# Value crossings of two groups in one set of four transfers, and the first token sums and the turned token weights one slot later

**Trace summary.** How to read it: one execution, slowest core, us unless ns; L and a number is a source line. 1 busy time by engine, 2 the same in 40 slices (tenths; PEclk the granted TensorE clock), 3 DMA queues, 4 the chain that set the end, 5 groups by cost and what they waited for, 6 DMA issues and landing times.

```text
span 426.3 us, 13657 instructions; the slowest of 8 cores (422.4 to 426.3 us)
## 1 busy us (share of the span) xinstructions
PE 412.0 (97%) x4828; PEld 364.2 (85%) x4828; DVE 360.9 (85%) x818; ACT 298.8 (70%) x1342; POOL 303.4 (71%) x581
## 2 busy tenths in 40 slices
PE   8889999999999999999999999999999999999975
PEld 7767899989989889989998899889899889688764
DVE  3988898998899888988989898998889888767756
ACT  4953877687677667766876776786678666777771
POOL 4924877877877787788768777877877786567732
PEclk9999999999999999999999999999999999999979
DMA  7436677667766776676676677666766654655553
GB/s 183 139 83 142 128 196 179 169 152 189 185 170 151 185 176 160 168 185 152 170 187 168 153 184 181 179 146 188 185 163 162 156 138 109 155 139 144 146 136 125
DMA packets 106997, 68.28 MB, mean 160 GB/s; under 512 B 73905, under 2 KB 90546, under 8 KB 106930
## 3 DMA queue, kind: packets, MB, share of 16 engines
q1 hardware_dynamic: 106930, 67.41, 63.3%
HBM read 17.04 MB, written 16.78 MB: 79 GB/s over the span
## 4 chain that ended last, share of the span: by engine, by line
PE 90%; DVE 5%; ACT 2%; issue 1%; DMA 1%; SPq 0%; POOL 0%; POOLq 0%; DVEq 0%
PE o_bank L592 16%; PE s_banks L556 15%; PE t_banks L570 13%; PE qk_bank L531 10%; PE vru_banks L542 7%; PE qk_bank L532 7%; PE qk_bank L533 7%; PE vru_banks L543 6%; PE vru_banks L544 6%; DVE vr L394 2%; ACT attn L329 2%; PE vru_banks L556 2%; PE t_banks L517 1%; DVE neg_max L407 1%; DVE xsum L386 1%
## 5 line engine op out<-in xcount | busy, mean ns | idle before, releaser
L273 POOL TENSOR_SCALAR attn<-attn,row_inv,unary 128x128 f32<-128x128 f32 x504 | 220.7, 455 | 102.6 <-DVE row_inv L413 102.5
L329 ACT ACTIVATE attn<-s_banks,neg_max 128x128 f32<-128x128 f32 x472 | 166.2, 378 | 94.9 <-DVE neg_max L407 94.1
L329 ACT ACTIVATION_READ_ACCUMULATOR attn<-s_banks,neg_max 128x1 f32 x472 | 102.2, 217 | 0.0
L378 DVE TENSOR_TENSOR qk<-qk_bank,offset 128x512 f32<-128x512 f32 x128 | 88.2, 689 | 15.1 <-PE qk_bank L533 7.8
L407 DVE TENSOR_REDUCE neg_max<-s_banks 128x4 f32<-128x512 f32 x118 | 76.0, 687 | 21.6 <-PE s_banks L556 21.6
L262 POOL TENSOR_TENSOR x_lo<-x_in,x_hi 128x512 fp32r<-128x512 f32 x64 | 81.7, 1281 | 13.0 <-ACT x_hi L305 13.0
L394 DVE TENSOR_TENSOR vr<-vru_banks,bvru 128x512 f32<-128x512 f32 x120 | 81.1, 676 | 3.1 <-PE vru_banks L544 1.7
L592 PE MATMUL o_bank<-v,attn_t 128*64 128x64 f32 x2048 | 74.8, 227 | 0.7 <-ACT attn_t L323 0.7
L592 PEld LDWEIGHTS o_bank<-v,attn_t 128*64 128x64 f32 x2048 | 65.9, 139 | 9.1 <-issue 1.7
L323 ACT COPY attn_t<-t_banks 128x512 f32<-128x512 f32 x123 | 68.4, 634 | 4.3 <-PE t_banks L570 4.3
L542 PE MATMUL vru_banks<-wvru_hi,x_lo 128*128 128x258 f32 x240 | 68.5, 285 | 2.3 <-DVE u_logit L400 1.9
(11 more groups left out here) (65 smaller groups left out, 438.1 us busy)
## 6 DMA issues: line engine op xcount, KB each, us to landing
x_in<-x SPq DMA_DIRECT2D x64, 256.0 KB, 3.3
qk<-qk SPq DMA_DIRECT2D x128, 128.0 KB, 3.5
v<-vr SPq DMA_DIRECT2D x256, 64.0 KB, 2.4
out<-o_sb SPq DMA_DIRECT2D x64, 256.0 KB, 3.3
wvru<-w_vru SPq DMA_DIRECT2D x1, 129.0 KB, 2.1
wqk<-w_qk SPq DMA_DIRECT2D x1, 128.0 KB, 4.5
b_row<-b_vru SPq DMA_DIRECT2D x1, 1.0 KB
bqk<-b_qk SPq DMA_DIRECT2D x1, 2.0 KB, 5.4
```

The lines of the kernel that those rows point to most:

```text
L273: last = nc.gpsimd.tensor_scalar(attn[:, c % ATTN_RING, g, b, :], attn[:, c % ATTN_RING, g, b, :], row_inv[:, c % ROW_RING, g, b:b + 1], u ...
L329: last = nc.scalar.activation(attn[:, c % ATTN_RING, g, b, :], score_banks(c)[:, g * BANK + b * N:g * BANK + (b + 1) * N], ACT.Exp, bias=n ...
L378: nc.vector.tensor_tensor(qk[:, s % QK_RING, which, :, 0:NH + 1:2, :].rearrange("p b g f -> p g b f"), qk_bank[:, :].rearrange("p (b g f) ...
```

**Old kernel.**

| what | measured |
|---|---|
| time, median of 3 | 426.37 us (424.75 to 427.68) |
| the profiled execution: its time; spans of cores | 428.13 us; 426.3 (core 0) to 422.4 (core 7) |
| TensorE matmul busy, core 0 | 412.0 us, 97% |
| VectorE; ScalarE; GpSimd busy | 360.9 us, 85%; 298.8 us, 70%; 303.4 us, 71% |
| busy share of 16 DMA engines, queue q1 | 63.3% |
| mean granted TensorE clock | core 0: 0.992; core 7: 1.000 |
| chain that ended last | TensorE 90%, VectorE 5%, ScalarE 2% |
| TensorE busy in 200 to 240 us | 40.00 of 40.00 us |
| slots in the middle: start to start of the score matmuls | 6.09 us (200.63 to 206.72) |
| slots without values: the same | 4.89 us (392.66 to 397.55) |
| on the chain in the first slots | last token sum ahead of the offset: 0.41 us at 23.75; token softmax product (`u_soft`): 1.29 us at 29.83 |

**Computes.**

```python
# inputs (2048, 128 tokens, 128), 2 heads
unary = inputs @ unary_w.T + unary_b
unary_weight = softmax(unary, axis=1).reshape(bs * n_head, -1, 1)
query = (inputs @ wq_w.T + wq_b).reshape(bs * n_head, -1, dph)   # a plain reshape: tokens are cut
key   = (inputs @ wk_w.T + wk_b).reshape(bs * n_head, -1, dph)   # in two halves, not by heads
value = (inputs @ wv_w.T + wv_b).reshape(bs * n_head, -1, dph)
mu_query = query - query.mean(axis=1); mu_key = key - key.mean(axis=1)
attn = unary_weight + softmax(mu_query @ mu_key.T / sqrt(dph), axis=2)
output = (attn @ value).reshape(bs, -1, 128) + inputs @ res_w.T + res_b
```

**Patch.** SyncE crosses the values of two groups at once: in every odd slot, at the slot's front, four transfers of 128 KB each in place of four of 64 KB in every slot, and one semaphore covers a pair of groups. On VectorE, the sums of group 8 are made in slot 0 and no longer at the end of slot -1; the reciprocal and the product of the token softmax move, within slot 1 of a span, behind the second value addition. The token weights are turned in slot 2 and copied in slot 3, no longer 1 and 2.

```diff
--- before.py
+++ after.py
@@ -113,7 +113,7 @@
 
         x_loaded = [sem(f"x_loaded{r}") for r in range(X_RING)]
         qk_crossed = [sem(f"qk_crossed{r}") for r in range(QK_RING)]
-        v_crossed = [sem(f"v_crossed{r}") for r in range(V_RING)]
+        v_crossed = [sem(f"v_crossed{r}") for r in range(V_RING // 2)]
         out_stored = [sem(f"out_stored{r}") for r in range(OUT_RING)]
         wvru_loaded, b_row_loaded = sem("wvru_loaded"), sem("b_row_loaded")
         wqk_loaded, bqk_loaded = sem("wqk_loaded"), sem("bqk_loaded")
@@ -207,13 +207,13 @@
 
             def token_values(t):
 
-                sp.wait_ge(vru_copied, 2 * t + 2)
-
-                wait(sp, o_ready, t - V_RING + 1)
+                sp.wait_ge(vru_copied, 2 * t + 4)
+                wait(sp, o_ready, t - V_RING + 2)
+                to, of = t % V_RING, t % VR_RING
                 for g in range(NH):
                     for h in range(NH):
-                        sp.dma_start(v[half(h), t % V_RING, g, :, :],
-                                     vr[half(g), t % VR_RING, h, :, :]).then_inc(v_crossed[t % V_RING], DMA)
+                        sp.dma_start(v[half(h), to:to + 2, g, :, :],
+                                     vr[half(g), of:of + 2, h, :, :]).then_inc(v_crossed[to // 2], DMA)
 
             sp.dma_start(wvru[:, :], w_vru).then_inc(wvru_loaded, DMA)
             load(0)
@@ -227,6 +227,8 @@
 
             for s in range(FIRST, GROUPS + 5):
                 e, ahead = s - 5, s + SPAN + X_RING
+                if exists(s - 3) and s % 2 == 1:
+                    token_values(s - 3)
                 if exists(e):
 
                     sp.wait_ge(o_copied, e + 1)
@@ -238,8 +240,6 @@
                                  qk[half(1), s % QK_RING, :, :, 0, :]).then_inc(qk_crossed[s % QK_RING], DMA)
                     sp.dma_start(qk[half(1), s % QK_RING, :, :, 1, :],
                                  qk[half(0), s % QK_RING, :, :, 2, :]).then_inc(qk_crossed[s % QK_RING], DMA)
-                if exists(s - 2):
-                    token_values(s - 2)
                 if ahead >= X_RING and exists(ahead):
 
                     sp.wait_ge(lo_ready, ahead - X_RING + 1)
@@ -444,7 +444,7 @@
                     dve.wait_ge(u_turned, span(s))
                     nc.vector.tensor_reduce(u_neg_max[:, :], logits_turned,
                                             AX.X, ALU.max, negate=True).then_inc(u_max_ready, 1)
-                if j == 2 and exists(s):
+                if j == 3 and exists(s):
                     dve.wait_ge(unary_turned, span(s))
                     nc.vector.tensor_copy(unary[:, s // SPAN % 2, :, :], weights_turned).then_inc(unary_copied, 1)
                 if exists(c):
@@ -467,6 +467,16 @@
                     inverse(c, 0)
                 if exists(u):
                     values(u, 0)
+                if s == 0:
+                    sums(u)
+                if exists(s) and exists(u + 1) and not on_scalar(u + 1):
+                    sums(u + 1)
+                if exists(c):
+                    inverse(c, 1)
+                if exists(s):
+                    centre(s, KEY)
+                if exists(u):
+                    values(u, 1)
                 if j == 1 and exists(s):
                     dve.wait_ge(u_exp_done, 2 * span(s))
                     nc.vector.reciprocal(u_inv[:, :], u_sum[:, :]).then_inc(u_inv_ready, 1)
@@ -476,15 +486,7 @@
                         u_exp[:, :, :].rearrange("p h (g f) -> p h g f", g=NH),
                         u_inv[:, :].unsqueeze(2).unsqueeze(3).broadcast_to([SPAN_BS, NH, NH, FH]), ALU.mult,
                     ).then_inc(u_soft_ready, 1)
-                if exists(s) and exists(u + 1) and not on_scalar(u + 1):
-                    sums(u + 1)
-                if exists(c):
-                    inverse(c, 1)
-                if exists(s):
-                    centre(s, KEY)
-                if exists(u):
-                    values(u, 1)
-                if s < 0 and not on_scalar(u + 1):
+                if s < -1 and not on_scalar(u + 1):
                     sums(u + 1)
 
             a, b, c, d = range(GROUPS - 4, GROUPS)
@@ -577,11 +579,11 @@
                     pe.wait_ge(offset_ready, span(s))
                 if exists(s) and s % SPAN == 1:
                     pe.wait_ge(u_exp_done, 2 * span(s))
-                if exists(s) and s % SPAN == 2:
+                if exists(s) and s % SPAN == 3:
                     pe.wait_ge(unary_copied, span(s))
 
             def weighted(d):
-                pe.wait_ge(v_crossed[d % V_RING], NH * NH * DMA * (d // V_RING + 1))
+                pe.wait_ge(v_crossed[d % V_RING // 2], NH * NH * DMA * (d // V_RING + 1))
 
                 wait(pe, o_copied, d)
                 for b in range(GROUP):
@@ -635,7 +637,7 @@
                         last = nc.tensor.transpose(logits_turned[:, h, :],
                                                    u_logit[:, s // SPAN % 2, :, h], ident[:, :])
                     last.then_inc(u_turned, 1)
-                if j == 1 and exists(s):
+                if j == 2 and exists(s):
 
                     pe.wait_ge(u_soft_ready, span(s))
                     pe.wait_ge(u_exp_done, 2 * span(s))
```

**Forecast.** The prediction took TensorE to bound the kernel up to slot 63, with SyncE's queue late in the drain. It summed 426.37 - 4.0 (drain) - 0.5 (start) to about 421.9 us, range 420.3 to 424.6.

**Effect.** The kernel needs nearly the same time, 0.35% less.

The changed kernel takes 425.28 us (median of 22 executions, 423.53 to 425.64), against 426.78 us for 22 executions of the kernel before. The ratio is 0.9965, with a 95% interval from 0.9955 to 0.9975: about 1.5 us faster, which is clear of the noise but a third of the 4.5 us that was forecast.

What follows compares the result with a forecast made beforehand.

Steps and rivals of the forecast that it cites:

- The middle of the kernel is bound by TensorE and does not change: Up to slot 63: TensorE busy 40.00 of 40 us in the middle, no matmul added or removed, so slots don't shorten.
- The forecast's way to the other side: In 8 spans: delayed crossings or later weights hold TensorE some 0.5 us each, giving 430.4 us; slower by over 1%: 0.05.
- SyncE's queue is late in the drain, and pairing the value transfers lets it keep up: Drain's short slots (4.89 us): SyncE's queue falls behind; with half as many value issues it should keep up on every core.
- That TensorE runs slower behind this wait: Drain, core 0: after TensorE stood 2.83 us for the last crossing, its 16 score matmuls took 2.08 us; core 7's 1.16.
- The worth of it, 4.0 us: Drain: a queue that keeps up brings the slowest cores down by about 4.0 us, core 7's lead over core 0.
- The start, 0.5 us: Front: 0.41 us of sums leave the chain, the 1.29 us product moves back; much returns later, so 0.5 us gained.
- the forecast's other way to the slow side: Odd slots: doubled value burst ahead of store and crossings delays those crossings, some 0.5 us in each of 8 spans.

**Why the forecast of 4.5 us became 1.5 us.**

**The middle of the kernel is bound by TensorE and does not change: right.** From the score matmuls near 200 us to those near 387 us the slots take 187.15 us before and 187.17 us after on core 0. The forecast's way to the other side, that token weights a slot later would hold TensorE by 0.5 us in each of 8 spans, did not come about either: these rows have no room for it.

**SyncE's queue is late in the drain, and pairing the value transfers lets it keep up: right, and this is the main cause of the measured gain.** In the short slots of the end the queue issues stores, query and key crossings and values in program order. An issue takes about 0.6 us for 64 KB (597 ns) as for 128 KB (602 ns), so half as many value issues free 1.2 us in each slot. The last crossing of queries and keys is issued at 406.5 and 405.4 us in two profiles of before (mean of the cores), at 403.5 us in the changed kernel. With the pairs alone, without VectorE's moves, the kernel took 0.9971 of the time before (0.9954 to 0.9988), and the median of its slowest core fell from 425.0 to 423.7 us. With all of the change but eight single issues in place of four paired ones it took 429.71 us, 1.0% more than the changed kernel, and TensorE waited 3.32 us on average for the last crossing, against 0.82 us in the changed kernel and 2.22 and 1.48 us in two profiles of before. Part of the lateness is not the number of issues as such: with single value issues in each slot one of the two last crossing issues took 1.0 to 2.4 us in place of 0.6 on 16 of 24 cores, with pairs on 1 of 24.

**That TensorE runs slower behind this wait: right.** Before, core 0 stood 2.83 us, and in the stretch from 410 to 416 us its granted clock was 0.50, the lower of its two levels (1.2 and 2.4 GHz); 16 matmuls took 2.08 in place of 1.16 us. Of the 4.0 us between core 0 and core 7, the slowest and the fastest of that profile, 2.04 us stood at the start of these matmuls (410.14 and 408.10 us), and 1.96 us came behind it. Cores whose mean clock shows such a fall were 39 of 216 before, 2 of 176 after, none of 88 with the pairs alone and 38 of 40 with eight single issues. Not every long wait does it: with the pairs alone one core stood 2.56 us and kept a granted clock of 1.00.

**The worth of it, 4.0 us: wrong, this is the step that failed.** The slowest core's span fell by 1.3 us with the pairs alone (medians of 425.0 and 423.7 us) and by about 1.5 us with the whole change. The forecast took the distance between the slowest and the fastest core of one profiled execution (426.3 and 422.4 us; last matmuls 421.99 and 417.99) and subtracted it from the median time. Two things were missed:

- The profiled execution of before was an unusually late one: 428.13 us, where the median is 426.78. Its slowest core had 426.3 us, but over 27 further executions the slowest core's span has a median of 425.0 us. So 1.3 of the 4.0 us were not there to be gained from the median.
- The fastest core is not where the slowest goes. Another kind of slow core had been hidden behind the first: one on which TensorE runs slow in the first matmuls of the kernel. In the profiled execution after the change it is core 1. Its bias matmuls take 1.22 in place of 0.70 us, its first value matmul begins at 8.67 us in place of 7.2 to 7.9, its first scores at 36.44 us in place of 34.03 to 34.69, and it ends at 423.3 us, when the other seven stand at 420.9 to 422.1: the 2 us are lost before the first scores and are not made up. Of 22 executions of the changed kernel, 16 have a slowest core of 423.3 to 423.8 us and took 425.10 to 425.64 us; in the other six no core goes above 422.8 us, and they took 423.53 to 424.61 us. (That those 16 have a slow starter is inferred from the spans; the matmuls themselves are seen only in the profiled executions, seven slow starters in four of the six profiles with warm-up matmuls.) The median over cores fell by 1.35 us (422.95 to 421.6), the median of the slowest core by about 1.5 us (425.0 to 423.45), and the time follows the slowest. Without any warm-up matmuls the median core was 0.7 us worse (422.3 us) and the time no worse (425.02 us): what sets it is the tail of the cores, not the typical one.

The two misses are 1.3 us (426.3 less 425.0) and about 1.7 us (423.45 less the 421.7 us that the medians of both dies show in the profile after). Together they are the 3.0 us between the 4.5 us of the forecast and the 1.5 us measured.

The Trainium skill, page "TensorE: Matmul & The Clock Gate", section "Part 1: The HAM clock gate (the "warmup" mystery)", states that the number of slow matmuls at a kernel's start varies from run to run for the same kernel. The rows here show the same between the cores of one execution: after the change the bias matmuls took 1.22 us on one and 0.70 to 0.81 us on the others. If every core's start varies, a time that is the slowest of eight will often hold a slow starter; by their spans, 16 of the 22 executions look like it.

**The start, 0.5 us: right in kind, and worth nothing by itself.** The way from the first value matmul to the first scores fell by 0.8 us (27.60 to 26.80 us on core 0); TensorE's waits of 0.47 us for the first query addition, of 0.34 us for the token softmax product and of 0.29 us behind it are gone. But with VectorE's moves alone the ratio was 0.9998 (0.9980 to 1.0016): TensorE reached the late crossing sooner and waited for it, and 34 of 88 cores fell in clock, against 39 of 216. With both parts the median core stands at 421.6 us, against 422.4 us with the pairs alone, so beside the pairs the typical core seems to get the 0.8 us. The time hardly does, as a slow starter sets it: the ratio is 0.9965 against 0.9971 with the pairs alone, a difference that these intervals do not establish.

**That the doubled burst might delay the store and the crossings behind it, the forecast's other way to the slow side: it did not** with four issues, 2.52 us in all. It did with eight, 5.24 us in all, which put the last crossing's issue at 407.2 us on average, later than in the kernel before.

What stays open: why some issues stall for 1.9 to 2.4 us in place of 0.6 (single ones do so before and after; the maximum for a value issue is 1.91 and 1.94 us), why pairs leave fewer such stalls at the last crossing, and why one crossing that was issued in time landed some 5 us later. What makes a core a slow starter is not known either. Which of VectorE's two moves brings more of the 0.8 us was not run alone.

**What to carry to other kernels.**

When the time is the slowest of eight cores, compare medians of the slowest core over many executions, and ask which other slow cores stand right behind those that a change cures: the gain ends there. On this queue an issue cost the same for 64 and for 128 KB (597 and 602 ns), so count the issues per slot where the slots are shortest, and keep the burst short ahead of the transfer that the last engine waits for. An engine that comes sooner to a wait that doesn't move has gained nothing, and its clock may fall for it.

**What the runs showed of the hardware that was not expected.**

- An issue on SyncE's queue took 597 ns (median) for 64 KB and 602 ns for 128 KB between partitions of SBUF, but single issues took up to 2.37 us.
- The granted clock in the records does not show the slow start: core 1 after the change has 1.00 in every stretch from 1 to 11 us, while its matmuls of 258 columns took 0.42 us until 10.75 us and 0.28 us behind. The Trainium skill, page "TensorE: Matmul & The Clock Gate", section "Seeing it yourself", warns that the trace events of the clock gate have been seen to be unreliable on trn2; here the durations are the safer witness.
- Thirteen warm-up matmuls made the kernel's typical core 0.7 us faster (421.6 against 422.3 us) and its time no faster (425.28 against 425.02 us). On the slow starter the eleven ahead of the bias matmuls take 5.06 us, as on four other cores (5.06 to 5.07 us), and the bias matmuls begin behind them at 6.64 us, still slow; without warm-up matmuls they began at 3.88 to 5.86 us.
